# One of eight tiles of an octet: its rows from one-hot products on TensorE instead of a gather, in the second repeat of a graph network

## The chip, the cores and the metric

The kernel runs on one core of a Trainium2 chip. The metric is the device time of one execution in microseconds (us). Before the change three runs took 8540.89, 8542.4 and 8544.12 us; the median is 8542.4 us. The engines are PE (TensorE; PEld is its weight load), DVE (VectorE), ACT (ScalarE), POOL (GpSimd) and SP (SyncE, which here only starts DMAs). 16 DMA engines move data between the core's memory SBUF and the chip's main memory.

## The reference, cut to what matters

There are 12500 nodes with 16 features, and 412500 edges sorted by their destination. `_L0_gnn_ref` runs twice over all edges (`NREPEATS = 2`), then a second, smaller stage and two layer norms follow:

```python
w = relu(edgefeats @ fnet_w1 + fnet_b1) @ fnet_w2 + fnet_b2      # per edge a 16x16 matrix
W = w.reshape(-1, nc, nc)
for _ in range(NREPEATS):
    xj = hx[edge_src]                          # a row of 16 numbers for each edge
    m = jnp.einsum('ei,eio->eo', xj, W)
    agg = jax.ops.segment_sum(m, edge_dst, num_segments=n_nodes)
    agg = agg * inv_deg[:, None]
    hx = _gru_cell(agg, hx, gru_w_ih, gru_w_hh, gru_b_ih, gru_b_hh)
```

The change touches `xj = hx[edge_src]` of the second pass: how an edge gets the row of its source node.

## The kernel before

**Tiles.** 128 edges are a tile (one edge on each partition), 8 tiles an octet, 16 octets a block. There are 3223 tiles, 403 octets and 26 blocks (`HB = 26`; the last has 3 octets). Each of the two repeats (`r = 0` and `r = 1`) goes over all 403 octets in order. `every_block` unrolls blocks 0 and 1, loops over pairs of blocks, and unrolls the last two.

**One octet.** POOL (`gather`, L792 to L801) issues 8 indirect DMAs, one for each tile: each reads 128 rows of 64 bytes from the node table in main memory (`in_x` in the first repeat, `hx_tab` in the second) into one of 8 slots of the ring `xg`. DVE (`spread_rows`, L1517) waits for the 8 transfers and multiplies the rows with one-hot slots into `xo` (L1523), then places the next octet's slots (`place_hots`, L1513). PE (`edge_sums`, L939) does 8 products with `slot_hot` (L952) and 8 with the hidden values `h_sb` (L956), and raises `octet_summed`. ACT (`sums_out`, L1155) copies the sums out of PSUM. POOL may issue octet q when octet q - 8 is summed (`hold(pool, octet_summed, q + 1)` with a start value of 8), so it can be up to eight octets ahead of PE.

**Every eight octets** PE sums a window of 64 tiles: `window_sums` (L971, 16 products, at the octets 1 and 9 of a block) and `window_merge` (L985 and L989, 15 products, at 3 and 11). DVE builds its tables (`row_hots`, L1536, at 0 and 8). Once a block there are `slot_hots` (L1500, DVE, octet 10), `edge_prep` (DVE, octet 1), `turn_edges` (PE, octet 6) and `edges_out` (ACT), which turn the edge numbers of the next block; POOL needs them at its first octet.

**The first repeat alone** computes the hidden values from the edges' attributes (L922, L936, L1152) and stores them in `h_tab`; the second loads them back, one DMA of 128 KB an octet, by SP (`h_load`, L569). The first repeat also counts how often a source appears under the first 416 destinations, for the later stage: ACT builds sign tables (L1132), DVE one-hot tables of 128 partitions x 125 columns, bf16, out of f32, with a scalar from SBUF (L1464, 8 an octet), and PE multiplies them (L907, bf16, 401 columns). The counting runs one block behind, so its last 19 octets stand in blocks 0 and 1 of the second repeat. The counts land in `hist`; near the end of the second repeat SP loads two quarters of it, 2.5 MB each, into `arena` (`h_rows`, L574, issued at octets 1 and 9 of block 24).

**What sets the order.** Each engine runs its own fixed list; semaphores join them (`hold` is a wait and an empty instruction). SP's list is in order too: before each `h_load` it waits until the octet is summed.

## Time and profile before

| what | value |
|---|---|
| median of three runs | 8542.4 us |
| the profiled execution's own time | 8539.02 us |
| its span (first to last instruction) | 8537.3 us |
| POOL busy | 6191.7 us (73%) |
| PE busy | 4107.0 us (48%) |
| PEld busy | 3051.9 us (36%) |
| DVE busy | 2777.5 us (33%) |
| ACT busy | 2365.3 us (28%) |

The span falls into the first repeat (up to about 4190 us), a stage that updates the nodes, the second repeat (from 4270 to about 8345 us), and an end of some 190 us. Busy time is summed over the span, so an engine that is light in one repeat and heavy in the other reads as medium: stages have to be read apart. An indirect DMA counts as busy for the time in which POOL prepares it; a short gap to the next one is put down to "issue", that is, nothing in the profile was waited for.

### The profile page before, as it was taken

How to read it: one execution, taken by the hardware profiler on the slowest of the kernel's cores; microseconds unless marked ns; L12 is line 12 of the kernel's file. 1: busy time of each engine (PE TensorE's matmuls, PEld its weight loads, DVE VectorE, ACT ScalarE, POOL GpSimd, SP SyncE). 2: the span in 40 equal slices, each digit the busy share in tenths (PEclk: the TensorE clock that was granted, in tenths of full speed). 3: DMA queues.
4: the chain of work that ended last, by engine and by line, in shares of the span. 5: the costliest groups of instructions: out<-in, count | busy, mean ns of one | idle time of the engine just before them, and what ended most of it. 6: DMA issues, size and time to landing. Idle time of an engine off the chain costs nothing.

```text
span 8537.3 us, 136242 instructions
## 1 busy us (share of the span) xinstructions
PE 4107.0 (48%) x37599; PEld 3051.9 (36%) x37599; DVE 2777.5 (33%) x8070; ACT 2365.3 (28%) x5909; POOL 6191.7 (73%) x6511
## 2 busy tenths in 40 slices
PE   2666676666666666666542332332332323322335
PEld 1444444444444444444432222222222222222225
DVE  2444444444444544444341111111111111111112
ACT  0454555555555555555340000000000000000001
POOL 5777777777777777777377777777777777777770
PEclk9556666666665665666665555555555555555555
DMA  4222222222222222222111111111111111111121
GB/s 54 34 38 37 38 36 37 38 36 38 38 38 36 37 37 38 37 39 35 37 34 21 23 22 22 22 22 22 22 22 22 22 21 22 23 22 22 21 43 37
DMA packets 1039521, 266.39 MB, mean 31 GB/s; under 512 B 817898, under 2 KB 1037154, under 8 KB 1037663
## 3 DMA queue, kind: packets, MB, share of 16 engines
q1 hardware_dynamic: 831413, 203.26, 12.6%
q0 software_dynamic: 207296, 53.35, 7.2%
q8 instruction: 383, 6.28, 0.3%
q14 instruction: 429, 3.51, 0.1%
HBM read 150.74 MB, written 105.78 MB: 30 GB/s over the span
## 4 chain that ended last, share of the span: by engine, by line
POOL 58%; issue 21%; PE 11%; DVE 5%; DMA 2%; SPq 1%; DVEq 1%; ACT 0%; POOLq 0%; ACTq 0%
POOL xg L798 58%; PE bank L907 5%; PE bank L971 2%; DVE arena L1523 2%; PE bank L956 2%; DVE hot_phi L1464 1%; PE bank L1082 1%; DVE fresh L1479 1%; PE bank L952 1%; PE bank L985 1%; DMA xg<-in_x,src_c 0%; DMA arena<-agg 0%; DMA hist<-zeros 0%; PE bank L1059 0%; PE bank L936 0%
## 5 line engine op out<-in xcount | busy, mean ns | idle before, releaser
L798 POOL DMA_INDIRECT xg<-hx_tab,src_c x3224 | 3063.7, 950 | 1055.1 <-issue 980.9
L798 POOL DMA_INDIRECT xg<-in_x,src_c x3224 | 3088.0, 958 | 1000.8 <-issue 994.4
L952 PE MATMUL bank<-slot_hot,xg 128*32 128x8 f32 x12896 | 322.9, 204 | 4175.5 <-DVE arena L1523 4174.9
L1523 DVE TENSOR_TENSOR arena<-bank,xg 128x1024 f32<-128x1024 f32 x806 | 983.3, 1220 | 3310.0 <-DMA xg<-hx_tab,src_c 3136.9
L952 PEld LDWEIGHTS bank<-slot_hot,xg 128*32 128x32 f32 x12896 | 268.8, 148 | 4558.0 <-issue 4557.5
L1132 ACT ACTIVATE arena<-steps_no,bias_c 128x401 bf16<-128x401 f32 x3224 | 1716.2, 621 | 15.7 <-DMA hx_tab<-arena 15.7
L1161 ACT COPY x_sb<-bank 128x16 f32<-128x16 f32 x806 | 137.2, 170 | 4176.1 <-PE bank L956 4170.0
L907 PE MATMUL bank<-arena,hot_phi 128*125 128x401 bf16 x3224 | 1239.0, 538 | 11.0 <-ACT arena L1132 7.9
L956 PE MATMUL bank<-arena,h_sb 128*32 128x128 f32 x12896 | 874.3, 415 | 0.0
L907 PEld LDWEIGHTS bank<-arena,hot_phi 128*125 128x125 bf16 x3224 | 651.3, 213 | 529.7 <-issue 325.9
L1478 DVE TENSOR_TENSOR h_most<-h_most,hwin 125x400 bf16<-125x400 bf16 x403 | 148.6, 369 | 1846.6 <-PE bank L907 1841.5
L971 PE MATMUL bank<-w2x,arena 128*128 128x64 f32 x3264 | 727.1, 413 | 0.0
L971 PEld LDWEIGHTS bank<-w2x,arena 128*128 128x128 f32 x3264 | 718.5, 311 | 0.0
L1464 DVE TENSOR_SCALAR hot_phi<-cols,phi_c 128x125 bf16<-128x125 f32 x3224 | 670.3, 297 | 26.7 <-issue 26.7
L956 PEld LDWEIGHTS bank<-arena,h_sb 128*32 128x32 f32 x12896 | 546.9, 166 | 2.1
L1143 ACT COPY eft<-bank 104x128 f32<-104x128 f32 x403 | 107.3, 266 | 1391.3 <-PE bank L922 1391.0
L985 PEld LDWEIGHTS bank<-a_sb,arena 128*128 128x128 f32 x2448 | 457.6, 282 | 25.6 <-issue 21.2
L985 PE MATMUL bank<-a_sb,arena 128*128 128x33 f32 x2448 | 464.6, 355 | 1.4 <-DVE a_sb L1545 1.4
L936 PE MATMUL bank<-w1x,eft 105*128 105x256 f32 x806 | 382.0, 572 | 23.6 <-ACT h_sb L1152 23.2
L1162 ACT COPY arena<-bank 128x256 f32<-128x256 f32 x806 | 303.2, 376 | 0.0
L1513 DVE COPY bank<-slot_hot 128x64 f32<-128x64 f32 x806 | 175.1, 217 | 228.9 <-ACT rel_c L1107 156.7
L1484 DVE SCALAR_TENSOR_TENSOR hwin<-bank,fresh 125x400 bf16<-125x400 f32 x403 | 231.7, 575 | 41.9
(181 smaller groups left out, 2258.6 us busy)
## 6 DMA issues: line engine op xcount, KB each, us to landing
xg<-in_x,src_c POOLq DMA_INDIRECT x3224
h_tab<-h_sb SPq DMA_DIRECT2D x403, 128.0 KB
xg<-hx_tab,src_c POOLq DMA_INDIRECT x3224
h_sb<-h_tab SPq DMA_DIRECT2D x403, 128.0 KB, 2.0
hist<-hwin SPq DMA_DIRECT2D x403, 97.7 KB
ef_sb<-in_edge_attr SPq DMA_DIRECT2D x100, 208.0 KB
arena<-hist SPq DMA_DIRECT2D x4, 2539.1 KB
agg<-win SPq DMA_DIRECT2D x102, 49.5 KB
```

The source lines that it names most:

```text
L798: pool.indirect_dma_start(out=xg[:, o % RING, k, 0:NC], out_offset=None, in_=rows_of, in_offset=bass.IndirectOffsetOnAxis(ap=src_c[:, par, ...
L907: mm = pe.matmul(bank[4 + o % 2][0:NP_, 0:NV + 1], hot_phi[:, o % 2, k, 0:NP_], signs[:, o % 2, k, 0:NV + 1], start=(k == 0), stop=(k == O ...
L936: pe.matmul(bank[2][:, 0:2 * P], eft[:, o % 2, :], w1x[:, :], start=True, stop=True).then_inc(h_summed, 1)
L952: pe.matmul(bank[o % 2][XW * j:XW * (j + 1), col:col + NS], xg[:, o % RING, k, :], slot_hot[:, par, OT * o + k, :], start=True, stop=True, ...
L956: mm = pe.matmul(bank[o % 2][HID * j:HID * (j + 1), P * g:P * (g + 1)], h_sb[:, o % HR, k, :], xo[:, o % 2, k, :], start=True, stop=True, ...
L971: mm = pe.matmul(to[:, :, NC + 1:], sums[:, i::NC], w2x[:, i, :], start=(i == 0), stop=(i == NC - 1))
L985: mm = pe.matmul(to, row_hot[:, j, P * k:P * (k + 1)], a_sb[:, par, j, :], start=(j == 0), stop=(j == 3 and not (k == 0 and carries)))
L1132: act.activation(signs[:, o % 2, k, 0:NV + 1], steps_no[:, :], ACT.Sign, bias=bias_c[:, par, OT * o + k:OT * o + k + 1]).then_inc(act_sign ...
L1162: act.copy(s_sb[:, o // WO, o % WO, :], bank[o % 2][:, 0:2 * P]).then_inc(s_copied, 1)
L1464: ins = dve.tensor_scalar(hot_phi[:, o % 2, k, 0:NP_], cols3[:, 0:NP_], phi_c[:, par, OT * o + k:OT * o + k + 1], None, ALU.is_equal)
L1484: dve.scalar_tensor_tensor(out=hwin[:, o % 2, 0:NV], in0=bank[4 + o % 2][0:NP_, 0:NV], scalar=-0.5, in1=fresh[:, :], op0=ALU.mult, op1=ALU ...
L1523: dve.tensor_tensor(xo[:, o % 2, :, :].rearrange("p k (n i) -> p k n i", n=NS), hots_at(o).unsqueeze(3).to_broadcast([P, OT, NS, NC]), xg[ ...
```

## The change

In blocks 2 to 24 of the second repeat, POOL issues 7 gathers an octet and not 8 (`by_hand`). The rows of each octet's last tile come another way, for two octets (a group, 256 edges) at a time, 184 groups in all:

- Once, at the start of the second repeat, SP loads the node table into SBUF (`xt_f`: node number = 128 h + l, with l on the partition). DVE splits it into three bf16 parts (`split_rows`), so that the sum of the three is the f32 value (`xt`, 3 parts x 13 column groups of 128 columns: 8 values of h times 16 features).
- For each group SP loads the 256 source numbers onto all partitions (`src_load`, 128 KB). DVE cuts them into their middle three bits and the rest (`cut_bits`), and builds 13 one-hot tables of 128 x 256 (`node_hots`, int32 in, bf16 out, scalar from SBUF), 7 in one octet and 6 in the next.
- PE multiplies each table with the three parts (`row_sums`, 21 and 18 products with 256 columns), which sum in one PSUM bank: for each edge the 8 candidates of 16 features. DVE masks the right one (`mask_rows`, 128 x 256), PE folds the eight candidates (`row_folds`, 2 products with 16 columns), ACT copies the rows into `xg` (`place_rows`). `spread_rows` then waits for `rows_placed` too.
- The work for a group whose first octet is x is placed ahead: DVE at x - 7 and x - 6 (tables) and x - 4 (mask); PE at x - 6 and x - 5 (products) and x - 3 (fold); ACT at x - 3.
- `xt` and the tables lie in `arena` where `hist` is loaded to. So `h_rows(0)` moves from octet 1 to octet 13 of block 24, and `h_rows(1)` from octet 9 of block 24 to octet 0 of block 25.
- A path that this input doesn't take (`tiles` of the last stage) runs in turns of 3 and not 6, and some start-up semaphores are merged into `cleared`. Two small tables more are made at the start (`node_no`, `part_i`).

```diff
@@ sizes
+TP = 1
+GE = 2 * TP * P
+XH, XG = 8, -(-NODES // (8 * P))
+HALF = XG // 2 + 1
+DGS = ([0, 1, 2, 3, 4, 5, 6], [7, 8, 9, 10, 11, 12])
+DHOTS = (7, 13)
+B0, B1 = 2, HB - 2
+BG = OPB // 2
+NGROUPS = (B1 - B0 + 1) * BG
...
@@ which octets
+        def by_hand(r, b):
+            return OT - TP if r == 1 and not (isinstance(b, int) and not B0 <= b <= B1) else OT
...
@@ SP
+            def src_load(b, o, n):
+                first = ((b + (o + 10) // OPB) * OPB + (o + 10) % OPB) * OT + OT - TP
+                hold(sp, bits_cut, n + 1)
+                sp.dma_start(src_all[:, o // 2 % 2 ^ 1, :].rearrange("p (a e) -> p a e", a=2),
+                             src_spread(first)).then_inc(src_all_in[o // 2 % 2 ^ 1], 16)
...
-                        if r == 1 and isinstance(b, int) and (b, o) == (HB - 2, 1):
+                        n = group_of(r, b, o, 10)
+                        if n is not None and o % 2 == 0:
+                            src_load(b, o, n)
+                        if r == 1 and isinstance(b, int) and (b, o) == (HB - 2, 13):
                             hold(sp, hwin_stored, 16 * (HOCT + 2))
-                        if r == 1 and isinstance(b, int) and b == HB - 2 and o in (1, 9):
-                            h_rows(o // 8)
+                            hold(sp, rows_placed, NGROUPS + 2)
+                            h_rows(0)
+                        if r == 1 and isinstance(b, int) and (b, o) == (HB - 1, 0):
+                            h_rows(1)
...
                     else:
+                        hold(sp, table, 16)
+                        hold(sp, xt_zero, 1)
+                        full = NODES // P
+                        sp.dma_start(xt_f[:, 0:full, :], hx_tab[0:full * P, :].rearrange("(h l) f -> l h f", l=P)
+                                     ).then_inc(xt_in, 16)
+                        sp.dma_start(xt_f[0:NODES - full * P, full, :], hx_tab[full * P:NODES, :]).then_inc(xt_in, 16)
                         for q in range(HR):
@@ POOL
-                    for k in range(OT):
+                    for k in range(by_hand(r, b)):
@@ PE
+                def row_sums(n, par, part):
+                    gs = range(HALF) if part == 0 else range(HALF, XG)
...
+                    hold(pe, node_hot_done, DHOT * n + DHOTS[part])
...
+                    for g in gs:
+                        for k in range(PARTS):
+                            mm = pe.matmul(bank[2 + par][:, 0:GE], xt[:, k, g, :], node_hot[:, g, :],
+                                           start=(g == 0 and k == 0), stop=(g == XG - 1 and k == PARTS - 1))
+                        mm.then_inc(node_hot_used, 1)
+                def row_folds(n, par):
...
+                    hold(pe, rows_masked, n + 3)
+                    for k in range(2 * TP):
+                        mm = pe.matmul(bank[2 + par][:, NC * k:NC * (k + 1)], own_rows[:, P * k:P * (k + 1)], fold[:, :],
+                                       start=True, stop=True)
+                    mm.then_inc(rows_folded, 1)
...
                         edge_sums(b, o, par)
+                        if o % 2 == 0:
+                            row_sums(group_of(r, b, o, 6), (o + 6) // 2 % 2, 0)
+                        else:
+                            row_folds(group_of(r, b, o, 3), (o + 3) // 2 % 2)
+                            row_sums(group_of(r, b, o, 5), (o + 5) // 2 % 2, 1)
@@ ACT
+                def place_rows(b, o, n, par):
...
+                    hold(act, rows_folded, n + 2)
+                    hold(act, octet_summed, HOCT + t0 + 2)
+                    slot = (o + 3) % RING
+                    act.copy(xg[:, slot:slot + 2, OT - TP:, 0:NC],
+                             bank[2 + par][:, 0:2 * TP * NC].rearrange("p (a k f) -> p a k f", a=2, f=NC)
+                             ).then_inc(rows_placed, 1)
@@ DVE
+                def cut_bits(n, par, pair):
+                    hold(dve, src_all_in[par], 16 * (pair + 1))
+                    hold(dve, node_hot_used, XG * n + HALF)
+                    hold(dve, rows_masked, n + 1)
...
+                    dve.tensor_scalar(low_bits[:, :], src_all[:, par, :], LOW, None, ALU.bitwise_and)
+                    dve.tensor_scalar(mid_bits[:, par, :], src_all[:, par, :], 7, 7, ALU.logical_shift_right,
+                                      ALU.bitwise_and).then_inc(bits_cut, 1)
+                    dve.wait_ge(bits_cut, n + 3)
+                def node_hots(n, part):
+                    gs = DGS[part]
+                    if part == 1:
+                        hold(dve, node_hot_used, XG * n + XG)
+                    for g in gs:
+                        ins = dve.tensor_scalar(node_hot[:, g, :], low_bits[:, :], node_no[:, g:g + 1], None, ALU.is_equal
+                                                ).then_inc(node_hot_done, 1)
+                def mask_rows(n, par):
+                    hold(dve, node_hot_used, XG * n + 2 * XG)
+                    hold(dve, rows_folded, n + 1)
+                    dve.scalar_tensor_tensor(out=own_rows[:, :], in0=mid_bits[:, par, :], scalar=mid_no[:, 0:1],
+                                             in1=bank[2 + par][:, 0:GE], op0=ALU.is_equal, op1=ALU.mult
+                                             ).then_inc(rows_masked, 1)
```

On PE, at the head of the loop over pairs of blocks of the second repeat (octets 0 and 1 of a block), stood before:

```order
L952 MATMUL bank<-slot_hot,xg 32x8 x8
L956 MATMUL bank<-arena,h_sb 32x128 x8
L97 REGISTER_ALU
L952 MATMUL bank<-slot_hot,xg 32x8 x8
L956 MATMUL bank<-arena,h_sb 32x128 x8
L97 ISA
L97 REGISTER_ALU
L967 MATMUL bank<-ident,x_sb 128x4x17
L971 MATMUL bank<-w2x,arena 128x4x16 x16
```

Now the same place reads as follows (L1029 and L1033 are `edge_sums`, L1049 the products with the node table, whose operands are both in `arena`, and L1059 the fold; the window's products come behind them):

```order
L1029 MATMUL bank<-slot_hot,xg 32x8 x8
L1033 MATMUL bank<-arena,h_sb 32x128 x8
L110 ISA
L110 REGISTER_ALU
L1049 MATMUL bank<-arena 128x256 x21
L110 REGISTER_ALU
L1029 MATMUL bank<-slot_hot,xg 32x8 x8
L1033 MATMUL bank<-arena,h_sb 32x128 x8
L110 REGISTER_ALU
L1059 MATMUL bank<-fold,arena 128x16 x2
L110 REGISTER_ALU
L1049 MATMUL bank<-arena 128x256 x18
```

Each octet's own products keep their place; the 21 or 18 new ones stand between them and what followed.

On DVE, at octets 1 and 2 of a block in the same loop (L1523 and L1513 are an octet's own work, L1265 to L1270 `edge_prep`, L1545 belongs to the window), stood before:

```order
L1523 TENSOR_TENSOR arena<-bank,xg 128x1024
L1513 COPY bank<-slot_hot 128x64
L97 ISA
L97 REGISTER_ALU
L1265 CAST src_t<-hsrc 128x128
L1266 CAST dst_t<-hdst 128x128
L1270 TENSOR_SCALAR rel_t<-dst_t 128x128
L97 REGISTER_ALU x2
```

Now, from the same octet 1 on (L1662 and L1649 are the octet's own work, L1687 and L1688 `cut_bits`, L1698 the tables):

```order
L1662 TENSOR_TENSOR arena<-bank,xg 128x1024
L1649 COPY bank<-slot_hot 128x64
L110 ISA x2
L110 REGISTER_ALU
L1687 TENSOR_SCALAR arena<-arena 128x256
L1688 TENSOR_SCALAR arena<-arena 128x256
L1690 REGISTER_ALU
L1698 TENSOR_SCALAR arena<-arena,node_no 128x256 x7
L110 ISA
L110 REGISTER_ALU
L1392 CAST src_t<-hsrc 128x128
```

The two cuts and seven tables stand behind the octet's own work at odd octets; at even ones a mask and six tables do.

## Rows read from the trace of the kernel before

**Rows 1.** The page's chain that ended last: by engine, then by line.

```profile
POOL 58%; issue 21%; PE 11%; DVE 5%; DMA 2%; SPq 1%; DVEq 1%; ACT 0%; POOLq 0%; ACTq 0%
```

**Rows 2.** Busy time by stretch: middle of the second, then of the first repeat.

```profile
core 0: us, PE busy (x) PEld busy (x) DVE busy (x) ACT busy (x) POOL busy (x), PEclk, DMA share, GB/s
4591.79:8125.50 3533.71, 1089.13 (x14124) 924.30 (x14124) 600.71 (x1254) 166.76 (x748) 2675.53 (x2816) 0.50 0.12 22
600.00:4000.00 3400.00, 2237.87 (x17138) 1530.44 (x17139) 1637.25 (x5327) 1764.12 (x4098) 2579.59 (x2693) 0.62 0.27 37
```

**Rows 3.** Waits from 4591.79 to 8125.50: us in total, times, longest.

```profile
DVE arena L1523 <- DMA xg<-hx_tab,src_c: 2868.7, 352, 8.9
```

**Rows 4.** Timeline, second repeat: first and ninth gather, DVE between (start, us).

```profile
6000.97 0.94 POOL L798 DMA_INDIRECT xg<-hx_tab,src_c  x1 [0.30 <-issue]
...
6008.50 1.23 DVE L1523 TENSOR_TENSOR arena<-bank,xg 128x1024 f32<-128x1024 f32 x1 [8.58 <-DMA xg<-hx_tab,src_c]
...
6010.95 0.95 POOL L798 DMA_INDIRECT xg<-hx_tab,src_c  x1 [0.30 <-issue]
```

**Rows 5.** Timeline of PE: a burst of bf16 products, window sums, a merge.

```profile
2005.02 2.89 PE L907 MATMUL bank<-arena,hot_phi 128*125 128x401 bf16 x8
...
6001.16 1.92 PE L985 MATMUL bank<-a_sb,arena 128*128 128x33 f32 x8
...
8241.19 7.12 PE L971 MATMUL bank<-w2x,arena 128*128 128x64 f32 x32
```

**Rows 6.** Granted clock around bursts of PE, first repeat (columns as in rows 2).

```profile
2042.50:2045.00 2.50, 2.50 (x37) 1.69 (x31) 0.00 (x0) 0.45 (x2) 1.89 (x3) 0.50 0.11 7
2045.00:2047.50 2.50, 2.50 (x12) 2.18 (x11) 0.85 (x2) 0.00 (x0) 1.89 (x3) 0.75 0.10 13
2047.50:2050.00 2.50, 2.50 (x13) 2.50 (x13) 2.41 (x12) 0.00 (x0) 1.89 (x3) 0.93 0.06 7
```

**Rows 7.** Groups by line and shape, 600 to 4000 us: one-hot tables, gathers, masks.

```profile
L798 POOL DMA_INDIRECT xg<-in_x,src_c x2673 | 2561.0, 958 | 814.6 <-issue 809.4 <-PE bank L956 5.2
L1464 DVE TENSOR_SCALAR hot_phi<-cols,phi_c 128x125 bf16<-128x125 f32 x2672 | 555.3, 297 | 26.5 <-issue 26.5
L1479 DVE SCALAR_TENSOR_TENSOR fresh<-bank,hwin 125x400 f32<-125x400 f32 x334 | 189.4, 567 | 0.0
```

**Rows 8.** The same, 4600 to 8000 us.

```profile
L798 POOL DMA_INDIRECT xg<-hx_tab,src_c x2711 | 2575.7, 950 | 826.2 <-issue 826.2
L1265 DVE CAST src_t<-hsrc 128x128 f32<-128x128 int32 x22 | 4.8, 217 | 0.0
```

**Rows 9.** Timelines: DVE bursts and the gathers beside them.

```profile
2009.53 1.68 DVE L1464 TENSOR_SCALAR hot_phi<-cols,phi_c 128x125 bf16<-128x125 f32 x8
2009.58 0.95 POOL L798 DMA_INDIRECT xg<-in_x,src_c  x1 [0.30 <-issue]
2010.83 1.00 POOL L798 DMA_INDIRECT xg<-in_x,src_c  x1 [0.30 <-issue]
...
8218.27 0.97 POOL L798 DMA_INDIRECT xg<-hx_tab,src_c  x1 [0.30 <-issue]
8218.39 1.39 DVE L1536 TENSOR_SCALAR arena<-cols,nrel 128x384 f32<-128x384 f32 x4
8219.55 1.05 POOL L798 DMA_INDIRECT xg<-hx_tab,src_c  x1 [0.30 <-issue]
...
8248.37 1.67 POOL L798 DMA_INDIRECT xg<-hx_tab,src_c  x1 [0.30 <-issue]
8248.70 1.22 DVE L1500 TENSOR_SCALAR slot_hot<-rel_c 128x128 f32<-128x128 f32 x8
```

**Rows 10.** The page's DMA queues: packets, MB, share of 16 engines' span.

```profile
q1 hardware_dynamic: 831413, 203.26, 12.6%
q0 software_dynamic: 207296, 53.35, 7.2%
```

**Rows 11.** Timeline: the second `h_rows` load, and the next octet's multiplication.

```profile
8220.13 0.43 SPq L574 DMA_DIRECT2D arena<-hist  x1
8238.11 1.23 DVE L1523 TENSOR_TENSOR arena<-bank,xg 128x1024 f32<-128x1024 f32 x1 [18.32 <-DMA xg<-hx_tab,src_c]
```

163 lines of the change are left out of this document (127 added, 36 removed).

## The prediction

> **What bounds the kernel now.** I read the chain of waits first: 58% of it is POOL and 21% is "issue", the gap between two instructions of POOL [rows 1]. So the gathers set the time, not what they fetch. Next the stretches: in the middle of the second repeat POOL issues 2816 gathers in 3533.7 us, 1.255 us each, while PE is busy 31% and DVE 17% of the time [rows 2]. Then the waits: DVE waits for the gathered rows in each of the 352 octets there, 2868.7 us in total [rows 3]; it is starved and nobody waits for it. Last the timeline: eight gathers take 6010.95 - 6000.97 = 9.98 us, 1.2475 each, of which 0.94 is busy and 0.30 the gap, and no wait for `octet_summed` stands between them [rows 4]. An octet of the second repeat lasts as long as its gathers' issue.
>
> **The removed gathers.** Blocks 2 to 24 are 23 x 16 = 368 octets, one gather less in each: 368 x 1.2475 = 459.1 us off POOL [rows 4]. An octet then takes 8.73 us and a group of two 17.5 us, and that is what every other engine must stay under.
>
> **PE, added.** 39 bf16 products of 256 columns a group. The nearest row is eight products of 401 columns in 2.89 us at a granted clock of 0.5 (1.2 GHz): with the last one's 0.54 us taken off, seven in 2.35, so 0.336 us each, about 401 columns at 1.2 GHz, with the weight loads hidden [rows 5]. By columns, 256 take 0.214, and 39 take 8.4 us. The fold is two f32 products; f32 products are recorded as two each, 8 records of this kind take 1.92 us [rows 5], so 4 take some 1.1. The work that was there is 1089.13 / 352 = 3.09 us an octet, 6.2 a group [rows 2]. Sum 15.7 of 17.5 us: 90%, at the lower clock throughout. It is uneven: at octets 1 and 3 the 18 products and the fold (4.9 us) meet a window's 7.1 or 6.6 us and the octet's own 1.5, 13 us against 8.7. PE then lags some 6 us and makes it up over the next octets, which need 6. POOL may be eight octets ahead, 70 us, so this costs nothing. Without that cover it would be 4 us a window.
>
> In the first repeat the granted clock rises from 0.50 to 0.75 and 0.93 behind a stretch in which PE did not pause [rows 6]; in the second it is 0.50 flat [rows 2]. Long streams of 256 columns may raise it, which would only widen PE's reserve: half price for the products is 4.2 us a group, and POOL stays the bound. I take no gain for it. The Trainium skill (TensorE: Matmul & The Clock Gate, Part 1) says the same in its way: throttled is the default, and sustained activity releases it. By that rule PE would need about 11.5 us a group, and the sum doesn't change.
>
> **DVE, added.** Tables with a scalar from SBUF: L1464 does 8 in 1.68 us for 125 columns and L1536 4 in 1.39 for 384 [rows 9]. With the last one's 0.28 and 0.41 taken off, a start to the next takes 0.20 and 0.33, so 256 columns about 0.26, and 13 take 3.4 us. That the input is int32 should not matter: a cast from int32 of 128 columns takes 217 ns [rows 8]. The mask is L1479's kind, 567 ns for 400 columns out of PSUM [rows 7], so some 0.42 here; the two cuts 0.6. With the 600.71 / 352 x 2 = 3.4 us of before [rows 2] this is 7.8 us of 17.5. DVE stays idle half of the time. Its tables stand behind the octet's own work, and the next octet's rows come 8.7 us later, so they are hidden. At the double price they would be hidden too.
>
> **POOL, slowed by DVE.** This is the term that decides the size. Gathers beside DVE work take longer: next to a burst of eight L1464 they read 0.95 and 1.00 us, next to four L1536 0.97 and 1.05, and one beside eight L1500 reads 1.67, 0.73 more than its usual 0.94 [rows 9]. L1500 has its operand in the instruction; the other two read a scalar from SBUF, as the new tables do, and hold POOL up far less. Lower bound: over the first repeat the gathers take (2561.0 + 814.6) / 2673 = 1.263 us, in the second (2575.7 + 826.2) / 2711 = 1.255 [rows 7, 8]: 8 ns a gather, 65 an octet, for eight tables and three more instructions, so 8 ns a table. Upper bound: the L1536 burst, (0.03 + 0.11) / 4 = 35 ns. The new tables' 256 columns lie halfway between 125 and 384; the first value stands on thousands of instructions, the other on one burst, so I take 15 ns. 13 tables are then 0.20 us a group. The cuts have their operands in the instruction like L1500, 0.73 / 8 = 0.09 each if they block likewise, nothing if too short to matter; I take 0.03 for both. Together 0.23 us x 184 groups = 42 us. Bounds: 13 x 8 ns = 0.10, so 19 us, or with no contention at all 0; and 13 x 35 + 180 = 0.64, so 117 us.
>
> The Trainium skill (SBUF — State Buffer, "SBUF: two separate sides") speaks against the change here: GpSimd and VectorE share a port pair under an exclusive lock, and whoever holds it keeps it for a whole instruction, while descriptors for GpSimd's DMAs cannot be written. The 1.67 us gather agrees with that; the bursts of L1464 don't show it across the burst. What it would make of the time if it held for the new tables is rival B.
>
> **The rest.** ACT's copy of 32 columns is under 0.2 us in an engine that is 5% busy [rows 2]. SP's 184 loads of 128 KB are like the `h_load` of each octet; the DMA engines are 12% busy there [rows 2]. At the start of the repeat the node table is loaded ahead of the first `h_load`: 12500 rows of 64 bytes. A packet takes 12.6% x 16 x 8537 / 831413 = 21 ns in SP's queue and 47 ns in POOL's [rows 10], so 16 to 37 us over 16 engines. PE starts that much later, half of POOL's lead of 80 us: nothing. DVE's split waits at octet 4 for the same load, nothing too. At the end the two `hist` loads stand 30 us nearer to the end; each holds the gathered rows back for 18 us [rows 11]. From the issue of the first, three octets of 8.7 and three of 10 us are left to POOL, 56 us. The second goes out when octet 398 is summed, behind the first's delay, after some 28 us, and is done at 47; then PE has three octets and a window sum of 7.1 to do, about 57, when the last rows land at 58 or so. I take 2 us, 0 to 15. The two tables at start-up are in POOL's pause.
>
> **The sum.** The profiled execution took 8539.0 us: 8539.0 - 459.1 + 42 + 2 = 8123.9. The median of the runs is 3.4 us above it: 8127.
>
> **Rivals.** A, *PE becomes the bound*: the load of the next weights (128 columns, 0.107 us at 1.2 GHz by the same rate) does not hide behind 256 columns as it does behind 401. Then 39 x 0.321 = 12.5, with 6.2 and 1.1 19.8 us a group, 184 x 19.8 = 3643 where 368 octets of 10.04 now take 3695 (1.255 x 8): 52 us faster, 8490. For it: PE would have no reserve, and short products pace at more than their columns (L971: 32 with 64 columns in 7.12 us, 0.22 each [rows 5]). Against it: that 0.22 fits a weight load that is as long as a product of 256 columns, so both could still run side by side at 0.22, and a PE without pause is granted more clock [rows 6]. 8%.
>
> B, *the tables lock POOL out*: a burst of 7 tables or 6 tables holds POOL as L1500 does, for its length less 0.4 us. Bursts of 1.8 + 0.5 (with the cuts) and 1.6 us cost 1.9 and 1.2, 3.1 us a group; 184 x 3.1 = 570, more than the 459 saved: 8540 - 459 + 570, 8653. It decides from 2.5 us a group on. For it: the 1.67 us row. Against it: L1464 has the same form and its burst of 1.68 us costs 0.07 [rows 9]. 5%.
>
> C, *the hand-offs come late*: five engines pass a group on in seven octets, and if PE's lag of 6 us at octets 1 to 4 delays the mask, DVE holds up the next octet's multiplication. It would have to exceed POOL's lead of eight octets to be seen; with a standing loss of 1 us a group 8310. 5%.
>
> D, *no contention*: 8085, inside the range. That fewer gathers are issued is beyond doubt, since the loop's list has seven an octet.
>
> **How the numbers follow.** The forecast has 82% (D in it), A 8%, B 5%, C 5%. Range: 8542 - 459 = 8083 at no contention, and 8083 + 117 = 8200 at the highest price, widened at the ends to 8078 and 8215 for the start and the end of the repeat. Within 0.2% of before (a measurement of this kernel tells no less) means 8525 to 8560: 4%, a mixture of A and B. Slower 6%, faster 90%.
>
> **What would show it.** POOL's gathers in blocks 2 to 24: seven an octet, gap 0.30, mean busy about 0.966 in place of 0.950, an octet of 8.84 us. The 21 products back to back in 4.5 us at 1.2 GHz, 2.3 at 2.4 GHz. 13 tables at 0.26. DVE still waiting for gathered rows in nearly every octet, not for `rows_placed`, and POOL not for PE. Octets near 10 us with POOL's gaps at "issue" would mean B; with POOL waiting for PE, A. The forecast is wrong if gathers stretch beyond 1.0 us on average.

## The result, and the profile after

The changed kernel takes 8088.5 us (median of four runs, 8087.09 to 8091.25); the kernel before, run beside it, 8541.65 us (8538.79 to 8544.12). The ratio is 0.947 with a 95% interval of 0.9454 to 0.9486. The forecast was 8127 us with a range from 8078 to 8215: the time lies inside it, 38.5 us below the forecast. The profiled execution took 8091.25 us, its span is 8089.3.

The page of the changed kernel, with the rows that answer to [rows 1] and [rows 7, 8]: busy time by engine; the chain that ended last, by engine; then groups of instructions by line (busy us, mean ns of one, idle time ahead of them and what ended it).

```profile
PE 5278.4 (65%) x45511; PEld 3897.7 (48%) x45511; DVE 3656.0 (45%) x11023; ACT 2399.1 (30%) x6093; POOL 5851.6 (72%) x6145
...
POOL 59%; issue 20%; PE 11%; DVE 5%; DMA 2%; SPq 1%; DVEq 1%; POOLq 0%; ACT 0%; ACTq 0%
...
L875 POOL DMA_INDIRECT xg<-in_x,src_c x3224 | 3088.7, 958 | 1001.0 <-issue 994.6
L875 POOL DMA_INDIRECT xg<-hx_tab,src_c x2856 | 2722.7, 953 | 944.4 <-issue 868.5
...
L1698 DVE TENSOR_SCALAR arena<-arena,node_no 128x256 bf16<-128x256 int32 x2392 | 740.4, 378 | 6.5
```

The chain reads as before: POOL and the gap between its instructions. Only the count has changed: 2856 gathers in the second repeat where there were 3224. Now blocks 2 to 24 of the second repeat as one stretch (columns as in [rows 2], which it answers), and what engines waited for from 4600 to 7600 us (us in total, times, longest), for [rows 3].

```profile
4601.46:7839.35 3237.89, 2285.35 (x22571) 1791.01 (x22575) 1488.96 (x4208) 207.72 (x963) 2452.90 (x2577) 0.73 0.18 32
```

```profile
DVE arena L1662 <- DMA xg<-hx_tab,src_c: 1390.0, 320, 7.0
...
POOL xg L875 <- issue: 727.5, 2387, 0.3
```

2576 gathers fill 3237.9 us, 1.257 us each, seven an octet: 8.80 us an octet. PE is busy 2285.35 / 184 = 12.4 us a group, and DVE 8.1. DVE still waits for the gathered rows, in 320 octets of some 340, and POOL waits in this stretch for nothing but its own issue. So the work added on PE and DVE lies under the gathers, as the forecast had it.

The timeline of one octet pair (start us, duration us; idle time before and its releaser in brackets):

```profile
6002.12 1.23 DVE L1662 TENSOR_TENSOR arena<-bank,xg 128x1024 f32<-128x1024 f32 x1 [5.54 <-DMA xg<-hx_tab,src_c]
...
6003.74 0.94 POOL L875 DMA_INDIRECT xg<-hx_tab,src_c  x1 [0.30 <-issue]
6003.77 1.80 DVE L1698 TENSOR_SCALAR arena<-arena,node_no 128x256 bf16<-128x256 int32 x6
...
6004.72 4.09 PE L1049 MATMUL bank<-arena 128*128 128x256 bf16 x21
...
6004.98 0.94 POOL L875 DMA_INDIRECT xg<-hx_tab,src_c  x1 [0.30 <-issue]
```

Six tables in 1.80 us, and the two gathers beside them keep their 0.94. The 21 products take 4.09 us.

Where the 448 us between the two spans lie, from the starts of the gathers in both traces:

| stretch | before, us | after, us | difference |
|---|---|---|---|
| up to the first gather | 58.6 | 58.3 | -0.3 |
| first repeat, first to last gather | 4105.8 | 4110.2 | +4.4 |
| between the repeats | 105.9 | 107.5 | +1.6 |
| second repeat, blocks 0 and 1 | 321.6 | 325.4 | +3.8 |
| blocks 2 to 24 | 3694.7 | 3237.9 | -456.8 |
| block 25 | 28.9 | 28.8 | -0.1 |
| from the last gather on | 221.9 | 221.1 | -0.8 |

The forecast for blocks 2 to 24 was -459.1 + 42 = -417.1. So 39.7 us of its error are there; the other stretches, given 2 us, cost 8.6, which takes 6.6 of it back. What is left, 33 us, is the distance from 8123.9 to the profiled 8091.25; that the profiled execution stood above its median this time and below it before makes the other 6.

The question for the experiments is thus why 184 groups of 13 tables, two cuts and a mask cost the gathers so little, when the bursts of [rows 9] had shown that some DVE bursts cost them much.

### The profile page after: what moved, and what is told of

The parts are those of the page before. It is cut to its first block, busy times and chain, and to the rows that moved or that the text cites. A ratio compares the mean times of both kernels' runs of the same rounds, so it can differ in the third digit from the quotient of the medians.

```text
span 8089.3 us, 159989 instructions
## 1 busy us (share of the span) xinstructions
PE 5278.4 (65%) x45511; PEld 3897.7 (48%) x45511; DVE 3656.0 (45%) x11023; ACT 2399.1 (30%) x6093; POOL 5851.6 (72%) x6145
## 4 chain that ended last, share of the span: by engine, by line
POOL 59%; issue 20%; PE 11%; DVE 5%; DMA 2%; SPq 1%; DVEq 1%; POOLq 0%; ACT 0%; ACTq 0%
POOL xg L875 58%; PE bank L984 4%; PE bank L1074 2%; DVE arena L1662 2%; PE bank L1033 2%; DVE hot_phi L1600 1%; PE bank L1190 1%; PE bank L1088 1%; DVE fresh L1615 1%; PE bank L1029 1%; DMA xg<-in_x,src_c 1%; DMA arena<-agg 0%; DMA hist<-zeros 0%; PE bank L1167 0%; PE bank L1013 0%
## 5 line engine op out<-in xcount | busy, mean ns | idle before, releaser
L875 POOL DMA_INDIRECT xg<-hx_tab,src_c x2856 | 2722.7, 953 | 944.4 <-issue 868.5
L1029 PE MATMUL bank<-slot_hot,xg 128*32 128x8 f32 x12896 | 310.9, 200 | 2554.6 <-DVE arena L1662 2534.1
L1662 DVE TENSOR_TENSOR arena<-bank,xg 128x1024 f32<-128x1024 f32 x806 | 982.7, 1219 | 1814.7 <-DMA xg<-hx_tab,src_c 1641.2
L1241 ACT ACTIVATE arena<-steps_no,bias_c 128x401 bf16<-128x401 f32 x3224 | 1716.4, 621 | 16.2 <-DMA hx_tab<-arena 15.7
L1029 PEld LDWEIGHTS bank<-slot_hot,xg 128*32 128x32 f32 x12896 | 255.7, 141 | 2891.2 <-issue 2885.6
L1049 PE MATMUL bank<-arena 128*128 128x256 bf16 x7176 | 1295.9, 362 | 0.0
L1049 PEld LDWEIGHTS bank<-arena 128*128 128x128 bf16 x7176 | 923.2, 133 | 354.1 <-issue 66.5
L1033 PE MATMUL bank<-arena,h_sb 128*32 128x128 f32 x12896 | 820.5, 394 | 0.0
L1698 DVE TENSOR_SCALAR arena<-arena,node_no 128x256 bf16<-128x256 int32 x2392 | 740.4, 378 | 6.5
L1033 PEld LDWEIGHTS bank<-arena,h_sb 128*32 128x32 f32 x12896 | 509.4, 158 | 3.7
L1088 PEld LDWEIGHTS bank<-a_sb,arena 128*128 128x128 f32 x2448 | 355.0, 225 | 8.5 <-issue 3.1
L1088 PE MATMUL bank<-a_sb,arena 128*128 128x33 f32 x2448 | 355.9, 302 | 1.4 <-DVE a_sb L1726 1.4
```

The costliest lines, as they stand in the source:

```text
L875: pool.indirect_dma_start(out=xg[:, o % RING, k, 0:NC], out_offset=None, in_=rows_of, in_offset=bass.IndirectOffsetOnAxis(ap=src_c[:, par, ...
L1029: pe.matmul(bank[o % 2][XW * j:XW * (j + 1), col:col + NS], xg[:, o % RING, k, :], slot_hot[:, par, OT * o + k, :], start=True, stop=True, ...
L1033: mm = pe.matmul(bank[o % 2][HID * j:HID * (j + 1), P * g:P * (g + 1)], h_sb[:, o % HR, k, :], xo[:, o % 2, k, :], start=True, stop=True, ...
L1049: mm = pe.matmul(bank[2 + par][:, 0:GE], xt[:, k, g, :], node_hot[:, g, :], start=(g == 0 and k == 0), stop=(g == XG - 1 and k == PARTS - 1))
L1088: mm = pe.matmul(to, row_hot[:, j, P * k:P * (k + 1)], a_sb[:, par, j, :], start=(j == 0), stop=(j == 3 and not (k == 0 and carries)))
L1241: act.activation(signs[:, o % 2, k, 0:NV + 1], steps_no[:, :], ACT.Sign, bias=bias_c[:, par, OT * o + k:OT * o + k + 1]).then_inc(act_sign ...
```

## The experiments

Two measures recur. "Blocks 2 to 24" is the stretch of the table above. The *excess of a burst* is worked out from the traces: for each burst of a DVE line, how much longer than 943 ns the gathers that overlap it are, in total, as a mean over the bursts from 4610 to 7500 us. A gather that overlaps two bursts is counted for both, so excesses don't add up exactly. The *position* of a burst is the time from the start of the last gather begun before it to the burst's own start.

### Gathers alone taken away

The kernel before with seven gathers an octet in blocks 2 to 24, and nothing in place of the eighth (its rows stay what an earlier gather left; the count that DVE waits for is lowered to match):

```
-                    for k in range(OT):
+                    for k in range(OT - few(r, b)):
                         pool.indirect_dma_start(
```

> The kernel before, with 7 gathers an octet in blocks 2 to 24 of the second repeat and nothing in their place: the last tile of an octet keeps the rows that lay in its slot. Theory (the added work costs POOL next to nothing): 368 gathers x 1.2475 us = 459 us less than before, about 8083, so the whole change is some 6 us above this kernel; POOL's gathers in those blocks 1.255 us each as before. Rival (the tables do slow POOL by the 42 us of the prediction, and something else gave 36 us back): this kernel is near 8047 or lower.

Measured: 8068.84 us (8068.09 to 8070.48), ratio 0.9445 [0.943, 0.9461], between the two expectations, 14 us below the first and some 22 above the rival's. Blocks 2 to 24 take 3220.9 us. Its row from 4610 to 7570 us, and the same of the changed kernel:

```profile
4610.00:7570.00 2960.00, 1047.77 (x13580) 889.99 (x13580) 581.76 (x1205) 160.09 (x718) 2238.15 (x2369) 0.50 0.13 24
```

```profile
4610.00:7570.00 2960.00, 2096.07 (x20732) 1641.61 (x20734) 1373.73 (x3889) 190.24 (x882) 2242.35 (x2355) 0.74 0.18 32
```

Double the PE work and 2.4 times the DVE work leave POOL with 2355 instructions in place of 2369. The whole price of what the change adds is 8088.5 - 8068.8 = 19.7 us by the medians. By the two traces it is 22.7: 17.0 in blocks 2 to 24 (92 ns a group, where I had 230), 2.7 in blocks 0 and 1, and 3.0 in the other stretches.

The removal itself gave 3694.7 - 3220.9 = 473.8, 15 more than 368 x 1.2475. The trace says why: the burst of eight `slot_hots`, once a block, stretched a gather beside it to some 1.6 us in each of the 18 blocks from 4610 to 7500 us of the kernel before ([rows 9] show one of a later block); with seven gathers an octet it fell elsewhere, and no gather in that stretch is over 1.3 us. In the changed kernel 13 are. One such burst of the kernel with only gathers removed:

```profile
5112.97 0.95 POOL L812 DMA_INDIRECT xg<-hx_tab,src_c  x1 [0.30 <-issue]
...
5113.71 1.23 DVE L1514 TENSOR_SCALAR slot_hot<-rel_c 128x128 f32<-128x128 f32 x8
...
5114.22 0.94 POOL L812 DMA_INDIRECT xg<-hx_tab,src_c  x1 [0.30 <-issue]
```

For this burst the position sets the price, in this kernel and in the others. In ten kernels that have this form (all but the one with half tables, where POOL waits), from 4610 to 7500 us, 106 bursts began within 0.5 us of a gather's start, and each cost at least 439 ns; 48 began 0.53 to 0.84 us after it, and none cost over 68. The position was 0.19 to 0.39 us in the kernel before (688 ns on average), and 0.62 to 0.84 here (7 ns). Each gather that was held in the kernel before ended 0.12 us behind the last of the eight instructions.

### The operand in the instruction

The tables compare with a number in the instruction and not with a column in SBUF, like L1500 in [rows 9]:

```
-ins = dve.tensor_scalar(node_hot[:, g, :], low_bits[:, :], node_no[:, g:g + 1], None, ALU.is_equal
+ins = dve.tensor_scalar(node_hot[:, g, :], low_bits[:, :], float(g * XH * P), None, ALU.is_equal
```

> The changed kernel, but the 13 one-hot tables of a group compare with a number in the instruction and not with one in SBUF (so the tables are right on one partition only). Theory (a scalar read from SBUF leaves gaps in which POOL gets through; without them a burst holds POOL as slot_hots does): the tables follow each other in 0.13 to 0.27 us, and the gather beside a burst of 6 or 7 is stretched by 0.5 to 1.4 us; 184 x (1.0 to 2.7) = 180 to 500 us slower than the changed kernel, 8270 to 8590. Rival (only the sum of VectorE's time counts, and it is far from full): as the changed kernel, 8088.

Measured: 8108.27 us (8108.07 to 8112.96), 0.9493 [0.9477, 0.9509]. Tables start every 200 ns in place of 263, and yet blocks 2 to 24 take 3258.7 us, 20.8 more. The timeline:

```profile
5999.87 1.71 DVE L1698 TENSOR_SCALAR arena<-arena 128x256 bf16<-128x256 int32 x7
6000.44 1.02 POOL L875 DMA_INDIRECT xg<-hx_tab,src_c  x1 [0.30 <-issue]
...
6009.69 1.43 DVE L1698 TENSOR_SCALAR arena<-arena 128x256 bf16<-128x256 int32 x6
...
6010.50 1.03 POOL L875 DMA_INDIRECT xg<-hx_tab,src_c  x1 [0.30 <-issue]
```

A burst costs 81 ns and not 21. The form of the operand matters in the direction I took from [rows 9], but it is not by itself what makes a 0.7 us stretch: the theory asked for 180 us or more, and 20 came.

### Each table built twice

Every table is first written to a spare place, from the same operands (a wait that keeps the two halves of a group in order is added):

```
+dve.tensor_scalar(spare_hot[:, g % 7, :], low_bits[:, :], node_no[:, g:g + 1], None, ALU.is_equal)
 ins = dve.tensor_scalar(node_hot[:, g, :], ...
```

> The changed kernel with each of the 13 tables built twice, the second copy into a tile that nobody reads. Theory (a table with a scalar from SBUF costs POOL next to nothing; VectorE has room): 8088 to 8100. With the 15 ns a table of the prediction: 13 x 184 x 15 ns = 36 us more, 8124. Rival (VectorE's time is late for the next octet): an octet lengthens by some 1.7 us, 8088 + 368 x 0.5 or more = 8270 and up.

Measured: 8079.22 us (8074.77 to 8085.06), 0.9455 [0.944, 0.9471], a little below all that was expected. DVE works half as much again in the same stretch, and POOL is not slower:

```profile
4610.00:7570.00 2960.00, 2102.52 (x20761) 1646.37 (x20759) 2066.22 (x6089) 190.72 (x884) 2240.71 (x2361) 0.73 0.17 32
```

Blocks 2 to 24 take 3230.8 us, 7 less than with single tables. The number of tables in a burst thus adds nothing that shows (17 ns a burst of twice as many, for 21). What moved is again the `slot_hots` burst: it cost 225 ns in place of 461, as 4 of its 20 bursts, and not 13, began within 0.5 us of a gather's start.

### Two tiles of an octet

`TP = 2`: six gathers an octet, and tables, cuts, mask and products on 512 columns.

> The changed kernel with TP = 2: two of eight tiles of an octet by products (512 columns each), 6 gathers an octet. POOL needs 7.5 us an octet, 15.0 a group. Theory (PE never pauses and is granted 2.4 GHz nearly throughout): products 39 x 0.215 = 8.4 us, its other work about 5.5: 13.9 of 15.0, POOL stays the bound, 8088 - 459 + up to 20 = 7630 to 7650. Rival (the granted clock stays at the 0.73 of the changed kernel's second repeat): products 11.4, others 7: 18.4 us a group, PE is the bound, 8088 - 3238 + 184 x 18.4 = 8236.

Measured: **7838.53 us** (7830.14 to 7845.42), 0.9172 [0.9157, 0.9187]. It beats both kernels by far, and neither expectation held: it is some 190 us above the first and 400 below the rival. Its row, its waits and a piece of its timeline:

```profile
4610.00:7570.00 2960.00, 2649.51 (x22785) 1606.09 (x23146) 1846.36 (x4191) 211.38 (x956) 2293.84 (x2188) 0.88 0.20 41
```

```profile
DVE arena L1687 <- PE bank L1049: 382.6, 104, 6.0
```

```profile
6010.55 2.86 DVE L1698 TENSOR_SCALAR arena<-arena,node_no 128x512 bf16<-128x512 int32 x7
6010.97 0.98 POOL L875 DMA_INDIRECT xg<-hx_tab,src_c  x1 [0.30 <-issue]
6012.25 1.29 POOL L875 DMA_INDIRECT xg<-hx_tab,src_c  x1 [0.30 <-issue]
6013.85 0.95 POOL L875 DMA_INDIRECT xg<-hx_tab,src_c  x1 [0.30 <-issue]
```

An octet takes 8.12 us; six undisturbed gathers would take 7.49. The 0.62 between them is contention: gathers of 1048 ns on average against 944, six times. A burst of tables now costs 573 ns, a burst of `row_hots` 933. PE is busy 90% of the time, at a mean granted clock of 0.88, and POOL still waits for it only 5.2 us in 3000. So a price that hardly existed for 256 columns is large for 512: seven tables in 2.86 us, 396 ns from start to start.

### Two tiles, tables in halves

The same, with each table and cut written as two instructions of 256 columns:

```
+for h in range(0, GE, 256):
+    ins = dve.tensor_scalar(node_hot[:, g, h:h + 256], low_bits[:, h:h + 256], node_no[:, g:g + 1], None, ALU.is_equal)
...
```

> The kernel with two tiles of an octet by products (TP = 2), its 13 tables of 512 columns and its two cuts each built as two instructions of 256 columns. There a burst of 6 or 7 tables of 512 columns stretched the gathers beside it by some 570 ns, one of 256 columns in the changed kernel by some 20. Theory (what POOL pays goes by the length of one VectorE instruction, steeply, not by VectorE's sum): VectorE is busier than with whole tables, yet POOL's gathers fall back from 1.05 to 0.96 us; POOL is the bound at 7.5 to 7.6 us an octet unless PE is: 7640 to 7720. Rival 1 (what counts is VectorE's busy sum): as with whole tables or slower, 7840 or more. Rival 2 (PE was the bound with whole tables and POOL only showed it): 7840, no change.

Measured: 7905.27 us (7898.9 to 7914.67), 0.9258 [0.9243, 0.9274], 67 us slower than whole tables. The time is where rival 1 put it, and yet the gathers did what the theory said: its two halves come apart. Groups of POOL from 4600 to 7600 us, whole tables and then halves:

```profile
L875 POOL DMA_INDIRECT xg<-hx_tab,src_c x2219 | 2324.8, 1048 | 676.2 <-issue 671.0 <-PE bank L1033 5.2
```

```profile
L875 POOL DMA_INDIRECT xg<-hx_tab,src_c x2181 | 2118.7, 971 | 862.5 <-issue 629.6 <-PE bank L1033 232.9
```

The gathers recovered, from 1048 to 971 ns. Those beside a burst of tables are 45 ns longer than 943 on average, with whole tables 224, though a burst now overlaps 3.6 of them and not 2.5. So the width of the instruction is what stretched them most. It isn't all: a burst costs 161 ns here and 21 in the changed kernel. And POOL now waits 232.9 us for PE. DVE is busy 76% of the time there and itself waits 324.1 us for PE's products (L1688); the loop products, mask, cut, tables, products had become the bound. The time went from contention into a wait, and more of it.

### Each product twice

```
+pe.matmul(bank[2 + par][:, 0:GE], xt[:, k, g, :], node_hot[:, g, :], start=(g == 0 and k == 0), stop=False)
 mm = pe.matmul(bank[2 + par][:, 0:GE], xt[:, k, g, :], node_hot[:, g, :], ...
```

> The changed kernel (one tile of an octet by products) with each of the 39 products of a group done twice, so the rows come out doubled. At the clock of 1.2 GHz PE would need 24 us a group of 17.6, at 2.4 GHz 4.3 + 4.3 + some 6 = 14.6. Theory (a PE without pauses is granted the higher clock, so PE's reserve is larger than 10%): no change, 8085 to 8100, with a granted clock of 0.85 or more in the second repeat. Rival (the clock stays at 0.73): 11.4 + 7 = 18.4 us a group, 8240.

Measured: 8087.55 us (8084.97 to 8091.85), 0.9469 [0.9454, 0.9485]: nothing. (The rows come out double.)

```profile
4610.00:7570.00 2960.00, 2517.01 (x27276) 2114.90 (x27274) 1382.30 (x3889) 190.53 (x882) 2242.43 (x2355) 0.87 0.18 32
```

39 more products a group would be 8.3 us at 1.2 GHz; with the 12.4 of the changed kernel that overruns the 17.6 that a group has. PE was busy only 421 us more in 2960, because its mean granted clock went to 0.87 from 0.74. So PE doesn't become the bound even at twice the added products (rival A), and the two-tile kernel shows what the room can be used for.

### Narrow tables

The tables write 8 of their 256 columns:

```
-ins = dve.tensor_scalar(node_hot[:, g, :], low_bits[:, :], node_no[:, g:g + 1], ...
+ins = dve.tensor_scalar(node_hot[:, g, 0:8], low_bits[:, 0:8], node_no[:, g:g + 1], ...
```

> The changed kernel with the 13 tables of a group written in their first 8 of 256 columns only (the rest are zeros), the same number of instructions, everything else as it is. It leaves only the width of the tables out. Theory (tables of 256 columns cost POOL some 20 ns a burst, 368 bursts): 7 us faster than the changed kernel, and the gathers beside the bursts at 0.945. Prediction's size of 15 ns a table: 36 us faster, 8052.

Measured: 8101.87 us (8097.1 to 8106.88), 0.9485 [0.9469, 0.9501]. With less work the kernel became 13 us *slower* than the changed one, where 7 us faster was expected. The intervals of the two ratios overlap, but no run of one kernel reaches the runs of the other, and blocks 2 to 24 take 3253.8 us, 15.9 more. The timeline of one bad place, then of a good one:

```profile
5102.04 0.89 DVE L1699 TENSOR_SCALAR arena<-arena,node_no 128x8 bf16<-128x8 int32 x6
...
5102.84 0.23 DVE L1715 TENSOR_SCALAR carry_hot<-rows,step_row 128x3 f32<-128x3 f32 x1
...
5102.97 1.41 DVE L1718 TENSOR_SCALAR arena<-cols,nrel 128x384 f32<-128x384 f32 x4
5103.01 2.17 POOL L875 DMA_INDIRECT xg<-hx_tab,src_c  x1 [0.30 <-issue]
5105.49 0.94 POOL L875 DMA_INDIRECT xg<-hx_tab,src_c  x1 [0.30 <-issue]
...
5032.01 1.50 DVE L1718 TENSOR_SCALAR arena<-cols,nrel 128x384 f32<-128x384 f32 x4
...
5031.74 0.94 POOL L875 DMA_INDIRECT xg<-hx_tab,src_c  x1 [0.31 <-issue]
5032.99 1.01 POOL L875 DMA_INDIRECT xg<-hx_tab,src_c  x1 [0.30 <-issue]
```

In the bad place the gather starts with the burst and ends at 5105.18, 0.80 us after the burst's end at 5104.38: nearly a whole gather, as if it had only then begun. In the good one it is DVE that lost 0.1 us (1.50 for 1.41) and the gather 0.07. Twenty-one gathers from 4610 to 7500 us are over 1.3 us beside `row_hots`; in the changed kernel none is. A burst of `row_hots` costs 552 ns, in the changed kernel 124. The tables' own bursts cost 56.

### The slot number in SBUF

`slot_hots` of the changed kernel compare with a column in SBUF:

```
-ins = dve.tensor_scalar(slot_hot[:, par, :, k], rel_c[:, par, :], float(k), None, ALU.is_equal)
+ins = dve.tensor_scalar(slot_hot[:, par, :, k], rel_c[:, par, :], cols3[:, k:k + 1], None, ALU.is_equal)
```

> The changed kernel, but slot_hots (8 one-hot tables of 128 columns once a block) reads the number to compare with from SBUF and not from the instruction. The gathers beside its burst are stretched by some 460 ns in the changed kernel and 690 in the one before. Theory (the gaps that a scalar from SBUF leaves let POOL through): under 100 ns a burst; 46 + 6 bursts in both repeats, 10 to 25 us faster than the changed kernel, 8065 to 8078. Rival (it is the output with a step of 8 numbers that holds POOL, or the place in the octet): no change, 8088.

Measured: 8082.67 us (8078.86 to 8088.9), 0.9461 [0.9445, 0.9476]; blocks 2 to 24 3229.0 us, 8.9 less. The time lies between the two expectations. The timelines, changed kernel and then this one:

```profile
5127.67 1.60 POOL L875 DMA_INDIRECT xg<-hx_tab,src_c  x1 [0.30 <-issue]
...
5127.94 1.22 DVE L1636 TENSOR_SCALAR slot_hot<-rel_c 128x128 f32<-128x128 f32 x8
```

```profile
5973.88 0.94 POOL L875 DMA_INDIRECT xg<-hx_tab,src_c  x1 [0.31 <-issue]
...
5974.08 1.75 DVE L1636 TENSOR_SCALAR slot_hot<-rel_c,cols 128x128 f32<-128x128 f32 x8
5975.12 0.94 POOL L875 DMA_INDIRECT xg<-hx_tab,src_c  x1 [0.30 <-issue]
```

The burst is half a microsecond longer (a start every 196 ns, not 135) and costs 125 ns where it cost 461; gathers over 1.3 us fall from 13 to 3. At the same positions, 0.10 to 0.36 us into a gather, 17 bursts of this form cost at most 5 ns each, and 12 of the other form in the changed kernel 511 to 719: there the form decides. The other three bursts, at 0.09, 1.06 and 1.16 us, cost 0.70 to 0.97 us.

The same edit stands in the first repeat too, and there it did the opposite. From 200 to 4150 us a burst costs 654 ns in place of 361 (24 bursts each), and the first repeat takes 4114.1 us for 4110.2. One of its bursts:

```profile
1495.57 1.71 DVE L1636 TENSOR_SCALAR slot_hot<-rel_c,cols 128x128 f32<-128x128 f32 x8
1495.70 1.78 POOL L875 DMA_INDIRECT xg<-in_x,src_c  x1 [0.30 <-issue]
```

There 19 of the 24 begin 0.85 to 1.24 us behind a gather's start, so in its end or in the gap behind it. Of these the slower form costs 666 ns on average, and 15 of the other form at such positions in the changed kernel 281. So by these bursts neither the form nor the position sets the price alone; the two together do. The interval of the whole time still overlaps that of the changed kernel; the evidence is the stretches.

### `row_hots` ahead of the tables

By now my theory was phase: the position of a burst sets its price. In `block_of` the call is moved up, past the mask and the six tables:

```
+                        w = window_before(b, o)
+                        wpar = (o // WO + 1) % 2
+                        if w is not None and o % WO == 0:
+                            row_hots(w)
                         if o % 2 == 0 and group_of(r, b, o, 4) is not None:
                             mask_rows(group_of(r, b, o, 4), (o + 4) // 2 % 2)
```

> One thing against the changed kernel: in every eighth octet VectorE writes row_hots (4 instructions of 384 columns and a carry) ahead of mask_rows and the six tables of that octet, and not behind them. The work is the same, only its place against the gathers moves, by the burst's 1.8 us, that is 0.55 us beyond one gather. Theory phase (what a burst costs GpSimd is set by where in a gather it falls): the mean excess of the gathers beside row_hots, 124 ns a burst in the changed kernel and 552 ns in the kernel with narrow tables, comes out anywhere in 0 to 1000 ns and away from 124, the tables' own at those octets may move too, and blocks 2 to 24 change by more than 3 us in either sense (46 bursts: -6 to +40 us), between 3232 and 3278 us for 3237.9. Rival total (the cost follows what VectorE does, wherever it stands): blocks 2 to 24 within 2 us of 3237.9, the kernel within 5 us of 8088.

Measured: 8087.14 us (8085.82 to 8092.04), 0.9468 [0.9455, 0.9481]; blocks 2 to 24 3239.0 us for 3237.9, the burst 106 ns for 124. That is the rival's line. `row_hots` bursts that began about 0.4 us into a gather (0.38 to 0.48) cost 131 ns here (13 bursts) and 686 in the kernel with narrow tables (16, of which 11 cost 0.95 to 1.0 us and 5 about 0.09). For `row_hots`, position against the gather alone does not set the price.

### `row_hots` ahead of narrow tables

The edits of the last two taken together, one theory further: what matters is what DVE issued without a gap just ahead of the burst.

> The tables write 8 of their 256 columns, as in the run that came out at 8101.9 us (so the rows from products are wrong values; 1/32 of the comparisons is done), and row_hots stand ahead of mask_rows and the tables. With the tables narrow and in front, row_hots cost the gathers beside them 552 ns a burst (46 bursts, some 25 us); with tables of 256 columns they cost 124 ns behind them and 106 ns ahead of them. Theory neighbours (what a burst costs depends on what VectorE issued without a gap just before it: seven instructions 133 ns apart, here): row_hots fall to about 100 ns a burst, blocks 2 to 24 to 3228 to 3238 us from 3253.8, the kernel to 8075 to 8088. Rival narrow (a kernel whose VectorE is done sooner sends its bursts into the worse part of the gathers wherever they stand): blocks 2 to 24 stay at 3248 to 3258 us, the kernel at 8095 to 8106.

Measured: 8079.18 us (8078.85 to 8084.0), 0.946 [0.9447, 0.9473]; blocks 2 to 24 3233.1 us, 20.7 less than with the narrow tables in front. `row_hots` fell from 552 to 87 ns a burst, and no gather beside them is over 1.3 us. Four instructions of 384 columns are cheap ahead of the tables, cheap behind tables of 256 columns, and dear behind seven instructions that start 133 ns apart.

### Two tiles with both edits

Two tiles, `row_hots` first, and the slot number in SBUF:

> Two tiles of an octet from products on 512 columns, as in the run of that kind (7838.5 us), with two edits: slot_hots compare with a column in SBUF in place of a number in the instruction, and row_hots stand ahead of mask_rows and the tables. In the run with two tiles the gathers beside row_hots were 933 ns longer a burst (46 bursts, 43 us) and those beside slot_hots 554 ns (23 bursts, 13 us). Theory phase: row_hots leave the place behind the six tables of 512 columns, where they fall into the middle of a gather, so part of the 43 us goes, and slot_hots lose some 8 us as they did alone with one tile: 7795 to 7835 us. Rival: the tables that now stand later take the hit over (573 ns a burst in that run), and only the 5 to 10 us of slot_hots are left: 7828 to 7860 us.

Measured: **7821.88 us** (7815.14 to 7833.4), 0.9155 [0.9143, 0.9168], the fastest kernel of this study; blocks 2 to 24 2969.8 us, 17.9 less than with two tiles alone. Its gathers:

```profile
L875 POOL DMA_INDIRECT xg<-hx_tab,src_c x2232 | 2319.7, 1039 | 680.1 <-issue 673.7 <-PE bank L1033 6.4
```

`row_hots` cost 344 ns a burst in place of 933, `slot_hots` 216 in place of 554, the tables 530 in place of 573. The time lies where the phase theory put it, but for `row_hots` that theory fell with one tile. Here the neighbours were tables of 512 columns, and the positions moved as well; which of the two counts is not shown. The two edits were not run apart, and the first repeat, where `slot_hots` cost 563 ns a burst, takes 4114.3 us (4109.4 with two tiles alone), as it did with one tile and this form.

## Why the prediction was right, and where it was not

**What bounds the kernel.** Right. The eighth gather's time came off in full, 459.1 us (and 14.7 more, for another reason), and POOL's issue is the bound after as before. Gathers alone taken away show it without any other change.

**PE.** Right in its prices: a product starts every 213 ns while the granted clock is 0.50 (I had 214), and four records of the fold take 1.04 us (1.1). The clock was left out of the sum, and it rises. Five windows of the changed kernel:

```profile
6030.00:6032.50 2.50, 2.50 (x22) 1.77 (x14) 2.25 (x9) 0.63 (x3) 1.89 (x2) 0.50 0.28 62
...
6035.00:6037.50 2.50, 2.50 (x14) 2.50 (x13) 0.88 (x1) 0.00 (x0) 1.89 (x2) 0.92 0.09 7
...
6040.00:6042.50 2.50, 2.50 (x16) 2.38 (x15) 0.18 (x1) 0.00 (x0) 1.89 (x2) 0.50 0.09 13
...
6047.50:6050.00 2.50, 2.50 (x33) 2.12 (x26) 2.46 (x9) 0.63 (x3) 1.89 (x2) 1.00 0.27 61
6050.00:6052.50 2.50, 2.50 (x26) 2.49 (x23) 0.17 (x1) 0.00 (x0) 1.91 (x2) 1.00 0.25 57
```

PE is busy throughout from 6030 us on. The granted clock is at 0.50 (1.2 GHz) at first, 0.92 and then 0.76 from 6035 to 6040, 0.50 again from 6040 to 6045, and 1.00 (2.4 GHz) from 6047.5, where a product starts every 109 ns. A group takes 12.4 us, between the 15.7 of the lower clock and the 11.5 of half-price products. The Trainium skill (TensorE: Matmul & The Clock Gate, Part 1) has sustained activity release the throttle. On average the runs agree: the mean granted clock was 0.50 in the kernel before, 0.74 in the changed one and 0.87 with doubled products, each with more work on PE than the last. The rows from 6040 to 6045 us don't follow it: 0.50 with no pause of PE.

**DVE.** Right: tables every 263 ns (0.26), two cuts in 0.5 us, 8.1 us a group (7.8). POOL, the bound, doesn't wait for it.

**POOL, slowed by DVE.** This is the step that failed: 42 us were forecast. The direction was right and the size was not. Measured, all that the change adds costs 17.0 us in blocks 2 to 24. Of this, `slot_hots`, which stretch gathers in the changed kernel and not in the one with only gathers removed, take 65 ns x 7 x 23 = 10.5 us (octet 11: a gather every 1314 ns for 1249). That leaves 6.5 us for tables, cuts and mask; the tables' bursts by their excess make 368 x 21 ns = 7.7. A table thus costs 21 / 6.5 = 3 ns and not 15, below my lower bound of 8 from the first repeat. And since the same `slot_hots` had cost the kernel before some 16 us, the net against it is 459.1 - 456.8 = 2.3 us. I had taken that stretch for a constant of the kernel; with seven gathers an octet it lies elsewhere. The prediction had named this kind of gather as a sign of what VectorE does to POOL, and put the change in it at nothing.

The reason that I gave for the choice, a price by columns between 8 and 35 ns, was an interpolation over something that isn't smooth. 256 columns cost 3 ns a table, 512 columns some 88 (573 / 6.5), and two halves of 256 in the same place 25 (161 / 6.5).

**The rest.** 2 us were forecast, 8.6 measured. *The split costs nothing* missed. Timeline of DVE and POOL, changed kernel:

```profile
4334.45 1.02 DVE L1675 CAST arena<-arena 128x1664 bf16<-128x1664 f32 x1
4335.50 1.89 DVE L1678 TENSOR_TENSOR arena<-arena 128x1664 f32<-128x1664 f32 x1
...
4334.05 1.54 POOL L875 DMA_INDIRECT xg<-hx_tab,src_c  x1 [0.30 <-issue]
4335.89 2.32 POOL L875 DMA_INDIRECT xg<-hx_tab,src_c  x1 [0.30 <-issue]
```

Here one instruction of 1.89 us holds a gather for 1.4 us beyond its 0.94. Four such gathers are most of the 3.8 us of blocks 0 and 1. I had asked whether the split is late for anyone, and not what it does to POOL. The two `hist` loads, given 2 us, cost nothing that the trace shows: block 25 and the end are 0.9 us shorter, and no wait of POOL stands there. The 4.4 us of the first repeat hold a wait of 4.1 us at 107 us for the load of `dst`, once. The nine kernels with the same first repeat took from 4104.1 to 4110.5 us for it, and the kernel before 4105.8, so that this belongs to the change is not shown.

**Rival B**, 8653, had every burst of tables hold POOL as a block. For tables of 256 columns that is refuted: 329 bursts, 21 ns each. For some other work the traces do show a hold: the 2.32 us gather above, the gather that ended 0.80 us behind the last of `row_hots`, and all 18 gathers beside `slot_hots` in the kernel before, which ended 0.12 us behind it. The Trainium skill (SBUF — State Buffer, "SBUF: two separate sides") states an exclusive lock between GpSimd and those VectorE instructions that use the port pair of the two, for the whole of one instruction. These held gathers agree with that, if the lock passes from one of the eight to the next; that it does so is argued, not shown. **Rival C** didn't show: POOL waits for no hand-off in these blocks. It came true in the kernel with half tables, where DVE and PE wait for each other (DVE 324.1 us for the products, PE 302.0 us for `spread_rows`). **D**, 8085, was nearest, by luck in part: it had 459 us for the removal and nothing for contention, and the traces have 473.8 and 17.0.

**What stays open.** Which property of a run of DVE instructions decides whether a gather gets in between. What is ruled out: DVE's total work (tables twice), the operand's form as the whole cause (81 ns, not 700), and, for `row_hots`, position against the gather alone. What is shown: width (512 against 2 x 256), position for `slot_hots` with the number in the instruction, the slower form for them at one range of positions and against it at another, and for `row_hots` the tables just ahead of them. An unbroken run of short starts is one reading that fits; no run isolates it.

## What to carry to other kernels

Where GpSimd's DMA issue bounds a kernel, count its instructions first: each taken away gave its full 1.25 us, and work put on PE and DVE in its place was nearly free, so look for how much more can be moved before asking what the first step costs. Beside such gathers instructions of up to 256 columns were cheap, and of 512 dear. The scalar in SBUF helped the tables, and helped or hurt `slot_hots` by where they fell, so try it in each stage and keep it where it pays. Look in the timeline for single gathers that are twice as long, and for how far into a gather the VectorE burst beside them starts: both move when anything else moves. When you halve an instruction to spare one engine, check the loop that it stands in; here that cost 67 us.
